# First stage of a three-stage Mamba and mixture-of-experts kernel: expert marking by match-replace, another order of the list search and of ScalarE's copies, first gather issued one stage earlier

### What is the reference?

```python
x = L0_attn_hidden_states                      # (1, 2048, 512)
xn = _layernorm(x, axis=-1)
# Mamba (D_INNER 1024, D_STATE 16, 4 taps, DT_RANK 32)
x_, gate = split(xn @ in_proj_w.T)
x_ = silu(causal_conv(x_) + conv_b)            # 4 taps for each channel
ts, Bm, Cm = split(x_ @ x_proj_w.T)            # 32 + 16 + 16 columns
dt = softplus(ts @ dt_proj_w.T + dt_proj_b)
# scan over tokens: state = state * exp(dt*A) + dt*B*x ; y = state . C
y = (y + x_ * D) * silu(gate);  out1 = y @ out_proj_w.T
# mixture of experts (E 64 experts, K 6 for each token, at most CAP 64 slots)
scores = softmax(xn @ gate_w.T);  topk_w, topk_i = top_k(scores, 6)
# the first 64 tokens that chose an expert, in token order, go through
# silu(t @ w_gate) * (t @ w_up) @ w_down, weighted by topk_w, and are summed
return x + out1 + out2 + shared_expert(xn)
```

### What was edited?

- The chosen experts are marked in another way. Before: the eight highest scores, their indices, six comparisons with an iota of the experts, a sum over the six, and a multiplication with the ranks. After: the eight highest scores, the last two set to -1, one match-replace for each of four groups of 128 tokens that writes -2 where one of the six stands, and one operation that compares with 0 and multiplies with the ranks.
- The search of every chunk stands behind its own last convolution, half of it ahead of the low part of the next chunk's x and half behind. That low part is made on VectorE, no longer on GpSimd.
- The ranks are turned ahead of tile 8 of the input projection in every chunk, and ScalarE takes them after the first tap of x tile 5.
- ScalarE's two copies of the turned x (plain, and the high part) stand apart, with a SiLU and a gate's SiLU between them; the SiLU of x tile 7 comes ahead of the last two gate tiles.
- The layer norm of the next chunk: statistics after convolution 3, normalisation after convolution 5.
- The lists are turned on TensorE into the small PSUM tile directly behind the last x-projection, and the first pair's tokens are gathered by GpSimd at the end of the first stage, into a tile that the stages share (it also holds the zeros before).

```diff
@@ -95,19 +95,13 @@
         sm = sb("exp_sum", [P, TJ])
         rs = sb("exp_rsum", [P, TJ])
         m8 = sb("top8", [P, TJ, 8])
-        ix = sb("top8_index", [P, TJ, 8], U32)
-        ixf = sb("top8_index_f", [P, TJ, 8])
-        with ExitStack() as own:
-            eioi = own.enter_context(nc.sbuf_tensor("expert_iota_i", [P, TJ, E], I32))
-        chosen = sb("chosen", [P, TJ, E])
-        eio = sb("expert_iota", [P, TJ, E])
+        marked = sb("chosen_marked", [P, TJ, E])
         tioi = sb("token_rank_i", [P, NCH * TJ], I32)
         tio = sb("token_rank", [P, NCH * TJ])
         sioi = sb("slot_iota_i", [E, CAP], I32)
         sio = sb("slot_iota", [E, CAP])
-        eq = tile_in.wu[:, :, :, :].rearrange("p a k i -> p (a k i)")[:, 0:TOPK * TJ * E].rearrange("p (k n) -> p k n", k=TOPK)
         wu_flat = tile_in.wu[:, :, :, :].rearrange("p a k i -> p (a k i)")
-        zl0, r0 = (wu_flat[:, TOPK * TJ * E + n * CH:TOPK * TJ * E + (n + 1) * CH] for n in range(2))
+        zl0, r0 = (wu_flat[:, n * CH:(n + 1) * CH] for n in range(2))
         val = sb("rank_if_chosen", [P, TJ, E])
         V = sb("rank_candidates", [E, CAP + CH])
         lst = sb("slot_rank", [E, CAP])
@@ -118,7 +112,7 @@
         lid2s = sb("slot_token_sums", [NP, 2 * CAP])
         xr = sb("conv_in", [P, ND, CH + TAPS - 1])
         xt = sb("conv_out", [P, ND, CH])
-        zero = sb("zeros", [P, XS])
+        zero = keep["xg"]
         sz = sb("silu_gate", [P, 2, CH])
 
         pT = ps("p_xT", [P, KH, CH])
@@ -127,8 +121,7 @@
         pS = ps("p_small", [P, CH])
         lg = pS[:, 0:TJ * E].rearrange("p (j e) -> p j e", j=TJ)
         pV = pS[0:E, :]
-        pL_gather = pIn[0][:, 0:NP]
-        pL_scatter = pIn[1][:, 0:NP]
+        pL_gather, pL_scatter = (pS[:, n * NP:n * NP + NP] for n in range(2))
 
         s_x, s_w = sem("x_loaded"), sem("weights_loaded")
         s_x0hi, s_x0lo = sem("first_x_hi_ready"), sem("first_x_lo_ready")
@@ -157,7 +150,7 @@
             order += [("x", d)] + ([("gate", d - 2)] if d - 2 < ND // 2 else [])
         order += [("gate", d) for d in range(ND // 2, ND)]
         w_cut = (0, ND // 2, ND + ND // 2, 2 * ND)
-        RSTD_AT, RANKS_TURN, X_TURN, SEARCHES, PER_CHUNK = 12, 12, 12, CAP // 16, (T // P) // (NCH - 1)
+        RSTD_AT, RANKS_TURN, X_TURN, SEARCHES, PER_CHUNK = 9, 8, 12, CAP // 16, (T // P) // (NCH - 1)
         bank = {tile: n % 2 for n, tile in enumerate(order)}
         XT_CUT = 5
         xt_v = io["xt_d"][0:STEPS].rearrange("(c d) p t -> c p d t", d=ND)
@@ -228,7 +221,6 @@
                     sp.dma_start(io["ts_d"][c][:, h * CH // 2:(h + 1) * CH // 2], ssm[E * h:E * h + RANK, :]).then_inc(s_bcs, 16)
                     sp.dma_start(io["bc_d"][:, own], ssm[E * h + RANK:E * h + E, :]).then_inc(s_bcs, 16)
                 if c == NCH - 1:
-                    sp.wait_ge(s_val, NCH)
                     sp.wait_ge(s_spread, 16 * NB * NB)
                     sp.wait_ge(s_dt0, 2)
                     tile_in.load_up(sp, 0)
@@ -261,7 +253,6 @@
             pool.affine_select(out=ident[:, :], in_=ident[:, :], compare_op=ALU.not_equal, fill=1.0, base=0,
                                pattern=[[-1, P]], channel_multiplier=1).then_inc(s_ident, 1)
             pool.memset(mhalf[:, :], -0.5).then_inc(s_const, 1)
-            pool.iota(eioi[:, :, :], [[0, TJ], [1, E]], base=0, channel_multiplier=0).then_inc(s_const, 1)
             pool.iota(tioi[:, :], [[-P, NCH * TJ]], base=T, channel_multiplier=-1).then_inc(s_const, 1)
             pool.iota(sioi[:, :], [[1, CAP]], base=0, channel_multiplier=0).then_inc(s_const, 1)
             pool.memset(BT[:, NCH * BTC:], 0.0).then_inc(keep["s_sel"], 1)
@@ -278,11 +269,6 @@
                 tile = d if half == "x" else ND + d
                 pool.wait_ge(s_whi, 2 * ND * c + (n + 1))
                 pool.tensor_tensor(wp[1][:, n % 2, :], win[:, tile, :], wp[0][:, n % 2, :], ALU.subtract).then_inc(s_wlo, 1)
-
-            def x_lo(c):
-
-                pool.wait_ge(s_xhi, c + 1)
-                pool.tensor_tensor(xp[1][:, c % 2, :, :], xnT[:, :, :], xp[0][:, c % 2, :, :], ALU.subtract).then_inc(s_xlo, 1)
 
             def first_diagonals(k):
 
@@ -314,22 +300,23 @@
                         first_dt()
                     if c == NCH - 1 and 2 <= n < 2 + ND:
                         first_diagonals(n - 2)
-                if c < NCH - 1:
-                    x_lo(c + 1)
             pool.wait_ge(s_zd, 16 * (1 + 2 * T // P))
             for a in range(2):
                 pool.dma_start(io["moe"][a * ROWS + T:(a + 1) * ROWS, :], io["moe"][a * ROWS:a * ROWS + CAP, :]).then_inc(keep["s_sc"], 16)
                 pool.wait_ge(keep["s_sc"], 16 * a + 16)
+            pool.wait_ge(s_xns, 16 * NCH)
+            pool.wait_ge(s_idx, 1)
+            pool.indirect_dma_start(zero[:, :], None, io["xn_d"],
+                                    bass.IndirectOffsetOnAxis(ap=gidx[:, 0:1].bitcast(U32), axis=0)).then_inc(keep["s_xg"], 16)
 
         @block.vector
         def _(dve):
             dve.memset(xr[:, :, CH:CH + TAPS - 1], 0.0).then_inc(s_conv, ND)
             dve.memset(V[:, :], 0.0).then_inc(s_dve, 1)
-            dve.wait_ge(s_const, 4)
-            dve.tensor_copy(eio[:, :, :], eioi[:, :, :]).then_inc(s_dve, 1)
+            dve.wait_ge(s_const, 3)
             dve.tensor_copy(tio[:, :], tioi[:, :]).then_inc(s_dve, 1)
             dve.tensor_copy(sio[:, :], sioi[:, :]).then_inc(s_dve, 1)
-            done = [4]
+            done = [3]
 
             def chain(ins):
                 done[0] += 1
@@ -391,23 +378,20 @@
                 for j in range(TJ):
                     chain(dve.max(m8[:, j, :], xs[:, j, H:XS]))
                 settled()
+                chain(dve.memset(m8[:, :, TOPK:], -1.0))
+                settled()
                 for j in range(TJ):
-                    chain(dve.max_index(ix[:, j, :], m8[:, j, :], xs[:, j, H:XS]))
+                    chain(dve.match_replace(marked[:, j, :], m8[:, j, :], xs[:, j, H:XS], -2.0))
                 settled()
-                chain(dve.tensor_copy(ixf[:, :, :], ix[:, :, :]))
-
-            def ranks(c):
-
-                settled()
-                for k in range(TOPK):
-                    chain(dve.tensor_tensor(eq[:, k, :].rearrange("p (j e) -> p j e", j=TJ), eio[:, :, :],
-                                            ixf[:, :, k:k + 1].to_broadcast([P, TJ, E]), ALU.is_equal))
-                settled()
-                chain(dve.tensor_reduce(chosen[:, :, :].rearrange("p j e -> p (j e)"),
-                                        eq[:, :, :].rearrange("p k n -> p n k"), AX, ALU.add))
-                settled()
-                dve.tensor_tensor(val[:, :, :], chosen[:, :, :],
-                                  tio[:, c * TJ:c * TJ + TJ].unsqueeze(2).to_broadcast([P, TJ, E]), ALU.mult).then_inc(s_val, 1)
+                dve.scalar_tensor_tensor(val[:, :, :], marked[:, :, :], 0.0,
+                                         tio[:, c * TJ:c * TJ + TJ].unsqueeze(2).to_broadcast([P, TJ, E]),
+                                         ALU.is_lt, ALU.mult).then_inc(s_val, 1)
+
+            def x_lo(c):
+
+                dve.wait_ge(s_xhi, c + 1)
+                dve.wait_ge(s_xnT, c + 1)
+                dve.tensor_tensor(xp[1][:, c % 2, :, :], xnT[:, :, :], xp[0][:, c % 2, :, :], ALU.subtract).then_inc(s_xlo, 1)
 
             def search(c, part):
 
@@ -432,34 +416,26 @@
             dve.sem_inc(s_xlo, 1)
             dve.wait_ge(s_w, 64)
             for c in range(NCH):
-                last = c == NCH - 1
-                if c > 0:
-                    for part in range(SEARCHES):
-                        search(c - 1, part)
                 conv(c, 0)
                 softmax_shift(c)
                 conv(c, 1)
                 conv(c, 2)
                 scores(c)
-                if last:
-                    ranks(c)
                 conv(c, 3)
+                if c < NCH - 1:
+                    ln_stats(c + 1)
                 conv(c, 4)
-                if not last:
-                    ln_stats(c + 1)
+                conv(c, 5)
+                if c < NCH - 1:
                     ln_norm(c + 1)
-                conv(c, 5)
-                if last:
-                    search(c, 0)
                 conv(c, 6)
-                if last:
-                    search(c, 1)
-                else:
-                    ranks(c)
                 conv(c, 7)
-                if last:
-                    search(c, 2)
-                    search(c, 3)
+                search(c, 0)
+                search(c, 1)
+                if c < NCH - 1:
+                    x_lo(c + 1)
+                search(c, 2)
+                search(c, 3)
             settled()
 
             chain(dve.tensor_tensor(lt1[:, :], lst[:, :], sio[:, :], ALU.add))
@@ -506,6 +482,8 @@
                     return
                 act.wait_ge(s_xTs, 16 * c)
                 act.activation(xnT[:, :, :], pT[:, :, :], ACT.Copy).then_inc(s_xnT, 1)
+
```

(36 more changed lines are left out.)

### What does the profiler show before the change?

How to read it: one execution, slowest core, us unless ns; L and a number is a source line. 1 busy time by engine, 2 the same in 40 slices (tenths; PEclk the granted TensorE clock), 3 DMA queues, 4 the chain that set the end, 5 groups by cost and what they waited for, 6 DMA issues and landing times.

```text
span 1351.9 us, 53063 instructions
## 1 busy us (share of the span) xinstructions
PE 1278.2 (95%) x21591; PEld 800.7 (59%) x21591; DVE 1096.0 (81%) x1260; ACT 903.6 (67%) x1920; POOL 867.6 (64%) x456
## 2 busy tenths in 40 slices
PE   6898989599999999999999999999999899999998
PEld 4666767355555545555455555455555578787876
DVE  5798989779999989999989999889999464655554
ACT  4655666478788878888878888678787243434343
POOL 3445348268998979989879898978998330303030
PEclk9999999789999999999999999999999899999999
DMA  7252544869999999999989999989898753122130
GB/s 288 101 229 104 215 152 163 265 176 306 265 312 274 308 276 252 312 285 290 302 238 311 293 274 313 280 263 310 246 313 285 231 198 123 65 83 104 52 134 31
DMA packets 129762, 304.86 MB, mean 226 GB/s; under 512 B 18560, under 2 KB 20352, under 8 KB 127872
## 3 DMA queue, kind: packets, MB, share of 16 engines
q1 hardware_dynamic: 122096, 285.13, 64.0%
q0 software_dynamic: 7600, 18.91, 7.3%
HBM read 213.91 MB, written 56.77 MB: 200 GB/s over the span
## 4 chain that ended last, share of the span: by engine, by line
PE 56%; DVE 12%; issue 7%; ACT 4%; DVEq 1%; DMA 1%; ACTq 0%; PEldq 0%; POOLq 0%
PE p_dBx L1315 15%; DVE state L1004 8%; PE p_dBx L1374 7%; PE p_y L1324 7%; PE p_g L1301 6%; PE p_g L1284 4%; PE p_dt L1264 3%; PE p_y L1385 3%; ACT dA L1154 2%; PE p_g L1385 2%; PE p_u L1385 2%; PE p_dt L1385 2%; PE p_u L1270 2%; DVE out_operand_parts L1039 1%; PE p_u L1284 1%
## 5 line engine op out<-in xcount | busy, mean ns | idle before, releaser
L1004 DVE TENSOR_TENSOR_SCAN state<-dA,state_carry,p_dBx 128x512 f32<-128x512 f32 x512 | 626.6, 1266 | 76.2 <-PE p_dBx L1315 72.3
L940 POOL TENSOR_TENSOR h_times_C<-state,C_bcast 128x1024 f32<-128x1024 f32 x128 | 315.8, 2467 | 60.4 <-DVE state L1004 59.6
L940 POOL TENSOR_TENSOR C_bcast<-state,C_bcast 128x1024 f32<-128x1024 f32 x128 | 318.6, 2764 | 28.9 <-DVE state L1004 28.3
L1315 PEld LDWEIGHTS p_dBx<-B_diagonals,step_rows 64*32 64x32 f32 x16384 | 236.4, 106 | 150.7 <-issue 148.6
L1315 PE MATMUL p_dBx<-B_diagonals,step_rows 64*32 64x128 f32 x16384 | 311.3, 276 | 11.8 <-DVE state L1004 7.4
L1154 ACT ACTIVATE dA<-dt_blocks_odd,A_par 128x512 f32<-128x512 f32 x256 | 169.6, 710 | 23.4 <-DMA dt_blocks_odd<-step_rows 23.4
L1154 ACT ACTIVATE dA<-dt_blocks_even,A_par 128x512 f32<-128x512 f32 x256 | 169.6, 710 | 12.2 <-DMA dt_blocks_even<-step_rows 12.2
L280 POOL TENSOR_TENSOR w_in_parts_lo<-C_bcast,w_in_parts_hi 128x512 fp32r<-128x512 f32 x64 | 89.9, 1407 | 106.6 <-ACT w_in_parts_hi L493 106.2
L954 POOL TENSOR_TENSOR step_rows<-step_rows 128x512 f32<-128x512 f32 x16 | 22.2, 1416 | 182.2 <-DMA step_rows<-moe 182.2
L371 DVE SCALAR_TENSOR_TENSOR conv_out<-conv_in,conv_w,conv_out 128x512 f32<-128x512 f32 x96 | 96.1, 1011 | 7.4 <-ACT conv_out L515 5.1
L1284 PE MATMUL p_u<-w_up_pair,step_rows 128*64 128x352 f32 x512 | 92.5, 480 | 2.7 <-issue 2.7
(11 more groups left out here) (185 smaller groups left out, 2086.2 us busy)
## 6 DMA issues: line engine op xcount, KB each, us to landing
w_gate_pair<-in_w_gate SPq DMA_DIRECT2D x32, 1408.0 KB
w_up_pair<-in_w_up SPq DMA_DIRECT2D x32, 1408.0 KB, 7.9
w_down_pair<-in_w_down SPq DMA_DIRECT2D x66, 512.0 KB
dt_blocks_odd<-step_rows SPq DMA_DIRECT2D x256, 64.0 KB
dt_blocks_even<-step_rows SPq DMA_DIRECT2D x240, 64.0 KB
w_down_pair<-in_w_down SPq DMA_DIRECT2D x33, 384.0 KB
g_d<-y_gated SPq DMA_DIRECT2D x33, 256.0 KB, 4.9
sz_d<-silu_gate SPq DMA_DIRECT2D x32, 256.0 KB, 2.1
```

What stands on the lines that cost most here:

```text
L940: pool.tensor_tensor(hc[m][:, b, :, :], hb[:, q, :, :], Cb[:, NM * (c % 2) + GS * m:NM * (c % 2) + GS * m + GS, :], ALU.mult).then_inc(s_h ...
L1004: ins = dve.tensor_tensor_scan(hb[:, g % NBUF, s, :], dA[:, g % NBUF, s, :], pB[:, g % 2, :].rearrange("p (t s) -> p s t", s=GS)[:, s, :], ...
L1315: ins = pe.matmul(out[DB * p:DB * p + DB, half, j, :, :], dtxT[k, j * P + DB * b:j * P + DB * b + DB], diag[k, ND * cp + 2 * j + p // 2, a ...
```

### What were the times without the change?

| what | value |
|---|---|
| median of 3 runs | 1353.33 us (1353.22 to 1354.02) |
| the profiled execution's own time | 1353.8 us |
| its span in the trace | 1351.9 us |
| TensorE busy (matmul), whole span | 1278.2 us (95%) |
| VectorE busy, whole span | 1096.0 us (81%) |
| first 264 us (first stage): TensorE, VectorE, ScalarE, GpSimd busy | 224.66, 226.36, 151.74, 124.37 us |
| stretch 180 to 200 us: TensorE, VectorE busy of 20 us | 17.38, 19.59 us |
| first instruction of the second stage | 263.68 us |

### What was expected?

The prediction took VectorE to set the first stage's pace and TensorE to bound the later stages. Gains of 9 + 4 + 2.35 + 0.3 = 15.6 us gave 1338 us, range 1331 to 1347 us.

### Faster or slower?

The edit saved 1.1% of the run time.

The changed kernel takes 1339.91 us (median of 4 runs, 1335.51 to 1345.08) against 1353.28 us: a ratio of 0.9891, 95% interval 0.9864 to 0.9918, or 13.4 us less. The four runs scatter by 10 us, where the four of the kernel before lay within 1.2 us; in the later comparisons that kernel scattered too (13 runs over 7.3 us, 10 runs over 5.8 us), so a wider scatter is not shown to come from the change. The profiled execution (1345.08 us, span 1343.2 us) is the slowest of the four, so its trace shows less gain than the median.

The account below looks back on a forecast made before the run.

Parts of the forecast that it names:

- the forecast 15.6 us: Whole kernel: total expected gain, summed as 9 + 4 + 2.35 + 0.3 us.
- VectorE sets the pace: First stage: VectorE, busy 226 of 264 us, makes TensorE wait; the change frees it of some 5 us a chunk.
- Gain at the chunk boundaries: First stage: TensorE regains 9 of some 13 us of waits, three at each chunk boundary.
- Gain at the stage's end: First stage's end: TensorE waits 4.9 us for the lists; 4 us of it counted as gain.
- The first gather ahead of the stage: Second stage's start: first pair's gather lands before it is wanted, 2.35 us; GpSimd's first memsets come about 0.3 us sooner.
- The strongest way to be slower: Chunk boundaries: late low part of x loses about 7 us at each of three, giving 1368 us; slower 0.05.
- The second stage does not simply shift: Second and third stages: forecast as bound by TensorE and shifting with the first stage's 15.6 us gain.

### Why was the prediction right in its time and wrong in its parts?

The time forecast, 1338 us with a range of 1331 to 1347 us, lies 2 us from the measured 1339.9 us. But its parts did not come as forecast: one was too small, one had the wrong sign, one is not to be seen in the time, and they made up for each other. In the profiled execution 13.3 us were won when the first pair's tokens are transposed on TensorE, near the forecast 15.6 us; they are 17.3 us won in the four chunks, 6.9 us lost at the stage's end and 2.9 us won at the start of the second stage, where gains of 9, 4 and 2.65 us had been forecast. That these sums lie so close is luck.

**What caused the gain.** TensorE's waits inside the first stage (for the normed x, the last SiLU, the ranks and the low part of the weights) fell from 5.5 + 5.6 + 2.1 + 6.9 = 20.1 us to 0.3 + 4.3 = 4.6 us, and the last x-projection came 17.3 us earlier. Neither half of the change does this. With the new marking alone the waits are 5.5 + 0.2 + 5.4 = 11.1 us and the kernel takes 1347.24 us against 1353.34 (ratio 0.9959, 0.9942 to 0.9975). With the new order and the old marking, the ranks turned ahead of tile 12 instead of tile 8, it takes 1361.92 us against 1355.37 (ratio 1.0044, 1.0024 to 1.0065). With both the ratio is 0.9891 (0.9864 to 0.9918), and 0.9865 (0.9843 to 0.9887) in a second comparison. The marking frees VectorE; the order turns the freed time into work that TensorE waits for. That was shown for the order as a whole; which of its moves matters most was not tried one by one.

**VectorE sets the pace: right.** The forecast took 7.7 us a chunk off VectorE for the comparisons and the sum and put 2.7 us back for the low part of x. Measured: those 30.7 us of the stage are gone, and the low part takes 2.36 us a chunk. Two things were not in it. The product with the ranks fell from 5.6 to 1.7 us in the stage, and the 96 convolution operations rose from 96.1 to 108.1 us, since more of them run while GpSimd works (the last part of this document has the figures). VectorE's busy time in the stage fell from 226.3 to 208.9 us, 4.4 us a chunk, near the 5 us forecast.

**Gain at the chunk boundaries: right in kind, mis-sized.** It was put at 3 us at each of three boundaries, 9 us, on the ground that waits for ScalarE and GpSimd would remain. The last x-projection came 17.3 us earlier: 5.0 us in the first chunk, 4.8 us in each of the next two (54.6 us instead of 59.4 us) and 2.7 us in the last. Nearly the whole of the listed waits went, and the wait for the weights' low part, 6.9 us before, fell to 4.3 us as well: before, ScalarE's two copies of the turned x ran without a pause, 3.7 us in all, and a wait of 0.9 us for the low part followed in the third chunk.

**Gain at the stage's end: wrong, and the step that failed.** The forecast counted 4 us for the lists, reading the end from TensorE's wait for them. The lists did come early, 18.4 us sooner, but the second stage only 10.4 us. Between the lists' last cast and the next stage there were 1.9 us before (261.82 to 263.68 us) and 9.8 us after (243.44 to 253.24 us). What ends the stage is the landing of its last stores: SyncE waits 2.8 us for the convolutions' outputs and 0.6 us for B and C, and reaches the barrier last. It did so before too, 1.9 us behind the lists, as SyncE's waits of 1.4 and 0.8 us for the same stores in the trace of before would have told. Of the 17.3 us won by the last x-projection the end gave back 6.9 us instead of adding 4.

**Why the stores land late is settled in part.** From the last x-projection's conversion to the next stage there were 8.5 us before and 15.4 us after. Of the 6.9 us more, 5.3 us lie ahead of the last store of the convolutions' outputs, which SyncE issues 7.1 us behind the conversion instead of 1.8 us: two stores of gates and eight loads of C, which the second stage needs, stand in its list between the two. Another 0.4 us lie in the issues behind it and 1.2 us between SyncE's last issue and the next stage. With these eight loads issued by GpSimd, SyncE's last issue came 3.9 us sooner. Its wait for the last large store was 3.7 us, against 2.8 and 1.6 us in the two traces of the changed kernel, and it was done at 250.1 us, against 253.0 and 252.0 us. Then it stood 2.7 us at the barrier, until GpSimd was through with the gather, and the stage began at 252.83 us, no sooner; the kernel took 1338.39 us. With the first gather also back in the second stage, it began at 250.48 us, though the last x-projection was converted 4.3 us later there, and with only the gather back at 249.82 us; these kernels took 1339.28 and 1339.23 us. So SyncE's list is a part of it, but not the only one. The DMA engines are near full there (shares of 0.84 to 1.07 in five stretches from 236 to 256 us). That leaves 6 to 7 us between the lists and the next stage even without the gather; that the bytes in flight set them is likely, but no run took these bytes away and nothing else.

The Trainium skill says in "Trainium Kernel Development and Optimization", section Key Constraints, that DMAs from the SP, ACT and POOL queues run on the same 16 DMA engines and interleave, and that issuing from several engines only saves the sequencer's issue time. The run with half of the loads on GpSimd agrees: 3.9 us of issue saved, and a wait for the landing that grew by 0.9 to 2.1 us.

**The first gather ahead of the stage: the wait went, its worth is not resolved.** The forecast gave 2.35 us for the wait in front of the first pair's transposes and 0.3 us for GpSimd's memsets. The transposes begin 4.8 us behind the stage's start instead of 7.6 us, 2.9 us less. With the gather put back in the second stage the wait of 2.6 us returned, but the stage began 2.4 us earlier than in the nearer of the changed kernel's traces, and the transposes came at 257.70 us against 256.97 and 258.01 us. The kernel took 1339.23 us, a ratio of 0.9887 (0.9862 to 0.9912), against 1336.66 us and 0.9865 (0.9843 to 0.9887) for the changed kernel beside it: 2.6 us more, but not told apart. A gather issued at the end of a stage can hold that stage open: in the run with the old marking SyncE waited 5.6 us at the barrier, and the next stage began 5.9 us after the gather's issue began. In the changed kernel it did not: GpSimd's drain behind the gather ended at 249.67 and 250.56 us in its two traces, 3.3 and 1.4 us ahead of SyncE. So the earlier start without the gather is no release from its hold; SyncE's last issue came 1.8 us earlier there, and the last stores landed 0.6 us sooner after it. Whether the gather's own bytes slowed them isn't shown.

**The strongest way to be slower** was that the low part of x, behind two rounds of search, would come after TensorE had ended its chunk. It didn't: in the third chunk it ran from 177.72 to 180.07 us, while TensorE was at the x-projection until 180.86 us. The margin is 0.8 us.

**The second stage does not simply shift.** The forecast had the later stages shift with the first. In the profiled execution 13.3 us were in hand at the first pair's transposes and 9.3 us at the last gather; in a second trace of the same kernel 14.3 and 12.6 us. The loss sits in the first steps and at the ends of the blocks of eight steps. The first such step took 29.6 us here, 27.4 us in the second trace, and 27.4 us before, and the granted clock was at its lower level, 0.50 (1.2 GHz), for some 7, 3 and 3 us in it; whether that or what idled TensorE ahead of it costs the time was not separated. The clock at the stages' seam does not differ: it is at 0.50 for 23 us in both kernels, from 241 to 264 us after and from 257 to 280 us before. Of the 3.1 us between the spans of the two traces some two thirds arise in the second stage; two traces can't say where all of the scatter comes from.

### What carries over to other kernels?

When a change takes work off the engine that sets the pace, ask first where the freed time lands: in the old order it may turn into idle time for the next input, and the reordering that pays with the lighter load can cost time with the heavy one. Read the end of a stage from the queue that reaches the barrier last, not from the engine that waits longest: SyncE's list of stores, 1.9 us behind the visible chain before, took 8 us of an 18 us gain. And a transfer issued early at a stage's end can hold the stage's barrier until it has landed; look whether it or another queue comes last.

### What did the runs show of the hardware?

- VectorE and GpSimd hold each other up. Before, the product with the ranks took 0.42 us in the last chunk, but 1.70 us beside GpSimd's subtraction of the low part of x, and ended 0.28 us after it; the sum, with a single input, ran undisturbed in between. Timeline of the kernel before:

```profile
184.87 4.82 POOL L285 TENSOR_TENSOR xT_parts_lo<-dt_blocks_even,xT_parts_hi 128x2048 fp32r<-128x2048 f32 x1
185.24 3.00 DVE L406 TENSOR_REDUCE chosen<-w_up_pair 128x256 f32<-128x1536 f32 x1
188.27 1.70 DVE L409 TENSOR_TENSOR rank_if_chosen<-chosen,token_rank 128x256 f32<-128x256 f32 x1
```

  The Trainium skill, "SBUF — State Buffer", section "SBUF: two separate sides", states that a VectorE operation with two SBUF inputs and a GpSimd operation that reads SBUF take a port pair that only one can hold, for the whole instruction; the 1.70 us above agree with it. The same work took VectorE 2.36 us where it took GpSimd 4.8 us.
- The convolutions' rise from 1011 to 1134 ns is of this kind. Operation by operation in the traces, a convolution operation that no GpSimd tensor operation overlaps took 748 ns before and 749 ns after. Before, 49 of the 96 overlapped one and took 1262 ns on average; after, 60 did and took 1365 ns.
- GpSimd's block does not end before a gather that it issued has landed, though nothing in that stage reads it. The drain that closes the block took 0.23 us in the kernel before and in the changed kernel with the gather put back, and 5.65, 6.27, 5.90 and 8.40 us in the four traces with a gather as GpSimd's last work. In the first of these it ended at 249.67 us, 0.2 us after the gather had landed (5.2 us from its issue at 244.25 us). The next stage hung on it in the last two (the old marking, and half of the C loads on GpSimd); in the changed kernel's two traces, the first two, SyncE came later still.
